# First layer of a Fourier mixer: the 128 wide outputs computed ahead of the 64 wide ones

**Trace summary.** How to read it: one execution, slowest core, us unless ns; L and a number is a source line. 1 busy time by engine, 2 the same in 40 slices (tenths; PEclk the granted TensorE clock), 3 DMA queues, 4 the chain that set the end, 5 groups by cost and what they waited for, 6 DMA issues and landing times.

```text
span 599.0 us, 16834 instructions; the slowest of 8 cores (593.3 to 599.0 us)
## 1 busy us (share of the span) xinstructions
PE 571.1 (95%) x6702; PEld 472.1 (79%) x6702; DVE 482.4 (81%) x937; ACT 421.9 (70%) x844; POOL 374.7 (63%) x481
## 2 busy tenths in 40 slices
PE   6969999999999999999999899999999999999795
PEld 5967777779998677769999677777999777776794
DVE  2745777789998688889999678888999778887797
ACT  5844777767776588877778478886777656666574
POOL 2018766723568977750567987771456997773397
PEclk9969999999999999999999999999999999999799
DMA  8953343201774544430687344450477310000155
GB/s 226 275 135 101 115 122 111 71 2 54 223 244 153 167 124 123 144 102 3 203 241 244 112 152 126 128 155 8 130 238 236 111 57 21 22 21 9 37 193 194
DMA packets 40426, 76.88 MB, mean 128 GB/s; under 512 B 6710, under 2 KB 12572, under 8 KB 40348
## 3 DMA queue, kind: packets, MB, share of 16 engines
q1 hardware_dynamic: 40192, 75.73, 41.1%
q10 hardware_dynamic: 156, 0.07, 0.0%
HBM read 45.08 MB, written 25.17 MB: 117 GB/s over the span
## 4 chain that ended last, share of the span: by engine, by line
PE 78%; DVE 9%; POOL 5%; ACT 3%; DMA 3%; issue 2%; SPq 0%; POOLq 0%; ACTq 0%
PE banks L612 12%; PE banks L647 11%; PE banks L542 10%; PE banks L605 7%; PE banks L570 5%; PE banks L640 5%; PE banks L678 3%; PE banks L574 3%; PE banks L576 3%; PE banks L575 3%; PE banks L680 3%; PE banks L679 3%; PE banks L653 3%; PE banks L692 2%; PE banks L693 2%; PE banks L694 2%
## 5 line engine op out<-in xcount | busy, mean ns | idle before, releaser
L492 POOL TENSOR_TENSOR ring<-ring,above 128x252 f32<-128x252 f32 x72 | 48.5, 673 | 103.8 <-DVE ring L1117 103.6
L483 POOL TENSOR_TENSOR imag_rest<-xs,inputs 96x512 f16<-96x512 f32 (+2 forms) x68 | 75.5, 1111 | 45.2 <-ACT inputs L804 37.0
L1077 DVE SCALAR_TENSOR_TENSOR banks<-banks,scaled,above 128x768 f32<-128x768 f32 (+1 forms) x60 | 60.7, 1012 | 53.2 <-ACT above L822 53.2
L476 POOL CAST inputs<-xs 96x1024 f16<-96x1024 f32 x60 | 62.0, 1033 | 50.2 <-DVE xs L1054 50.2
L822 ACT ACTIVATE above<-banks,scaled 128x768 f32<-128x768 f32 (+1 forms) x60 | 53.4, 890 | 44.1 <-PE banks L647 44.1
L678 PE MATMUL banks<-gh_high,zt 128*128 128x128 f16 x384 | 70.9, 222 | 5.8 <-DVE zt L1100 5.8
L486 POOL TENSOR_TENSOR inputs<-xs,inputs 96x512 f16<-96x512 f32 (+2 forms) x68 | 75.7, 1112 | 0.0
L542 PE MATMUL banks<-fx_scaled,xt 128*128 128x128 f32 x576 | 75.0, 276 | 0.0
L679 PE MATMUL banks<-gh_rest,zt 128*128 128x128 f16 x384 | 70.9, 222 | 0.0
L680 PE MATMUL banks<-gh_low,zt 128*128 128x128 f16 x384 | 70.9, 222 | 0.0
L542 PEld LDWEIGHTS banks<-fx_scaled,xt 128*128 128x128 f32 x576 | 69.3, 192 | 0.6
(11 more groups left out here) (186 smaller groups left out, 1957.0 us busy)
## 6 DMA issues: line engine op xcount, KB each, us to landing
xt<-x SPq DMA_DIRECT2D x47, 512.0 KB, 4.1
ring<-x SPq DMA_DIRECT2D x72, 256.0 KB, 3.9
out<-ring SPq DMA_DIRECT2D x72, 256.0 KB, 2.8
out<-xt SPq DMA_DIRECT2D x24, 256.0 KB, 2.0
inputs<-imag_rest SPq DMA_DIRECT2D x56, 96.0 KB, 2.1
xt<-x SPq DMA_DIRECT2D x2, 256.0 KB, 3.9
zt<-w SPq DMA_DIRECT2D x1, 192.0 KB
zt<-w SPq DMA_DIRECT2D x1, 144.0 KB
```

Of the source, the lines that this page charges most:

```text
L476: nc.gpsimd.tensor_copy(high[k % 2][0:C, :, 0:m * P], xs[k % 2][:, :, 0:m, :].rearrange("c r k m -> c r (k m)")).then_inc(x_high, 1)
L483: nc.gpsimd.tensor_tensor(imag_rest[k % 2][:, 0:m * P], imag, high[k % 2][0:C, 1, 0:m * P], ALU.subtract).then_inc(imag_ready, 1)
L1077: nc.vector.scalar_tensor_tensor(d, d, lam[n % 2], above[:, 0:m, :], ALU.add, ALU.min).then_inc(z_ready, 1)
```

**Starting point.**

| | before |
| --- | --- |
| time, median of 3 runs | 603.0 us (602.77 to 603.83) |
| the profiled execution: its time, its span | 600.81 us, 599.0 us |
| spans of the 8 cores | 593.3 to 599.0 us |
| TensorE busy | 571.1 us, 95% of the span |
| VectorE busy | 482.4 us, 81% |
| ScalarE busy | 421.9 us, 70% |
| GpSimd busy | 374.7 us, 63% |
| TensorE's share of the chain that ended last | 78% |
| TensorE busy in 180 to 230 us, in the steps | 47.85 us of 50 us, granted clock 1.00 |

**Reference program.**

```python
xs = jnp.fft.rfft2(x, axes=(1, 2)).reshape(B, H, W // 2 + 1, 8, 96)   # x: 4 x 128 x 128 x 768, f32
xr, xi = jnp.real(xs), jnp.imag(xs)
o1r = relu(einsum('bxyhi,hio->bxyho', xr, w1[0]) - einsum('bxyhi,hio->bxyho', xi, w1[1]) + b1[0])
o1i = relu(einsum('bxyhi,hio->bxyho', xi, w1[0]) + einsum('bxyhi,hio->bxyho', xr, w1[1]) + b1[1])
o2r = einsum('bxyho,hoi->bxyhi', o1r, w2[0]) - einsum('bxyho,hoi->bxyhi', o1i, w2[1]) + b2[0]
o2i = einsum('bxyho,hoi->bxyhi', o1i, w2[0]) + einsum('bxyho,hoi->bxyhi', o1r, w2[1]) + b2[1]
z = softshrink(o2r, 0.01) + 1j * softshrink(o2i, 0.01)
out = jnp.fft.irfft2(z.reshape(B, H, W // 2 + 1, 768), s=(H, W), axes=(1, 2)) + x
```

**Modification.** Stage C computes `t1` first and `t2` second, and signals after each as before. ReLU and rest are taken in the same order. In chunk 0, bank 2 goes to `t1` and bank 5 to `t2`. The wait that guards a bank used late by the previous image's stage F goes with its bank: chunk 0 waits for the one before `t2`, chunk 1 for the one before `t1`, which is now its first matmul.

```diff
             if k == LAST - 1:
                 return bank(0), bank(1)
-            return bank(5 if k == 0 else 3), bank(2)
+            return (bank(2), bank(5)) if k == 0 else (bank(3), bank(2))
...
+                if k == 1 and n:
+                    pe.wait_ge(evened, n * GROUPS)
                 for q, (w, v) in enumerate(terms):
                     if q == 2 and is_packed(k):
                         pe.wait_ge(packed[k % 2], packed_count(n, k))
+                    last = nc.tensor.matmul(t1_bank[:, 0:m * P], w[:, 0:P], v[:, 0:m * P],
+                                            start=q == 0, stop=q == len(terms) - 1)
+                last.then_inc(c_done, 1)
+                if k == 0 and n:
+                    pe.wait_ge(evened, n * GROUPS - 1)
+
+                for q, (w, v) in enumerate(terms):
                     for o, first, end in t2_halves(k):
                         last = nc.tensor.matmul(t2_bank[o, 0:(end - first) * P], w[:, P:P + O_ROW],
                                                 v[:, first * P:end * P],
                                                 start=q == 0, stop=q == len(terms) - 1)
-                last.then_inc(c_done, 1)
-                if k <= 1 and n:
-                    pe.wait_ge(evened, n * GROUPS - 1 + k)
-                for q, (w, v) in enumerate(terms):
-                    last = nc.tensor.matmul(t1_bank[:, 0:m * P], w[:, 0:P], v[:, 0:m * P],
-                                            start=q == 0, stop=q == len(terms) - 1)
                 last.then_inc(c_done, 1)
...
                 act.wait_ge(c_done, 2 * (n * NCH + k) + 1)
+                nc.scalar.activation(t1_high[k % 2][:, 0:m * P], t1_bank[:, 0:m * P], ACT.Relu).then_inc(o_high, 1)
+                act.wait_ge(c_done, 2 * (n * NCH + k) + 2)
                 cols = slice(0, first_half(k) * P)
                 nc.scalar.activation(t2_high[k % 2][:, cols], t2_bank[:, cols], ACT.Relu).then_inc(o_high, 1)
-                act.wait_ge(c_done, 2 * (n * NCH + k) + 2)
-                nc.scalar.activation(t1_high[k % 2][:, 0:m * P], t1_bank[:, 0:m * P], ACT.Relu).then_inc(o_high, 1)
...
+                        rest_t1(n, k + 1)
                         rest_t2(n, k + 1)
+                        continue
+
+                    if k + 1 < NCH:
                         rest_t1(n, k + 1)
-                        continue
-
-                    if k + 1 < NCH:
                         rest_t2(n, k + 1)
-                        rest_t1(n, k + 1)
```

More of the change, by code:

```diff
@@ L1058, in rest_t2 @@
                 t2_bank = o_banks(k)[1]
-                dve.wait_ge(o_high, 2 * (n * NCH + k) + 1)
+                dve.wait_ge(o_high, 2 * (n * NCH + k + 1))
                 cols = slice(0, first_half(k) * P)
                 nc.vector.scalar_tensor_tensor(t2_rest[k % 2][:, cols], t2_bank[:, cols], 0.0, t2_high[k % 2][:, cols],
-                                               ALU.max, ALU.subtract)
+                                               ALU.max, ALU.subtract).then_inc(o_ready, 1)
             def rest_t1(n, k):
                 m = len(CHUNKS[k])
-                dve.wait_ge(o_high, 2 * (n * NCH + k + 1))
+                dve.wait_ge(o_high, 2 * (n * NCH + k) + 1)
                 nc.vector.scalar_tensor_tensor(t1_rest[k % 2][:, 0:m * P], o_banks(k)[0][:, 0:m * P], 0.0,
-                                               t1_high[k % 2][:, 0:m * P], ALU.max, ALU.subtract).then_inc(o_ready, 1)
+                                               t1_high[k % 2][:, 0:m * P], ALU.max, ALU.subtract)
             def shrink(n, k):
```

**After the run.** Change in run time: -1.1%.

| | before | after |
| --- | --- | --- |
| time, median of 4 runs each | 603.41 us (602.77 to 605.95) | 596.97 us (596.37 to 599.31) |
| span of the slowest core, one profiled execution | 599.0 us | 594.9 us |
| TensorE busy | 571.1 us, 95% | 565.0 us, 95% |
| VectorE busy | 482.4 us | 481.2 us |
| ScalarE busy | 421.9 us | 422.2 us |

The ratio after to before is 0.9887, 95% interval 0.9862 to 0.9912: faster by 1.1%, 6.4 us. The other engines do the same work in the same busy time within 1.2 us. TensorE lost 6.1 us of busy time between the two slowest cores shown here, and 4.6 us as a mean of all eight (568.9 to 564.3 us), with the same 6702 matmuls.

The account below looks back on a forecast made before the run. TensorE was taken to set the time inside a step. One switch of four saved, 0.10 us in each of 4 x 17 chunks, gives 6.8 us, about 6 after waits: 603.0 - 6 = 597.0 us, range 592 to 600.5.

Parts of the forecast that it names:

- The price of a switch: TensorE's passages between full, half-column and half-row matmuls: each costs 0.10 us extra, read from distances between starts.
- The direct switch: Half-width straight to 64-row matmuls, seen in no row: expected to cost 0.10 us too; if free, about 591 us.
- The sum: One switch fewer in each of 4 images x 17 chunks, 0.10 us each: 6.8 us, about 6 us after waits.
- the swallowing: TensorE's waits at the image starts were to absorb some of the 6.8 us, leaving about 6 us.
- The evictions: ScalarE and VectorE: evictions keep their lengths, end with the shorter one, both ready sooner after the last first-layer matmul.
- The strongest way to the other side: ScalarE and VectorE wait for wide outputs; TensorE waits 0.15 us a step in about 50: 610 us; slower, chance 0.06.
- The moved wait: The wait for the third bank stands behind a wait for the spectrum at an image's start; should cost nothing.

Follow-up runs that it names:

- the last series: The unchanged kernel after, 624.04 us, ratio 0.9938 to the kernel before, run together with the kernel after using the old eviction order, 623.18 us, ratio 0.9921.

**Why the prediction was right.**

**Forecast of the time.** It was 597.0 us within 592 to 600.5; the measured median is 596.97 us against 603.41 us for the kernel before, ratio 0.9887 (0.9862 to 0.9912). The main cause is the one that was named: TensorE sets the time within a step, and in most steps it now changes three times, not four, between matmuls over the whole array, over half of its columns and over half of its rows. A step became 0.10 us shorter, 5.06 to 4.96 us. With one wide matmul put back between the half-width and the 64-row ones, all else of TensorE's order as after but for the first chunk's banks and waits, and the evictions as before, four changes were back, the step was 5.06 us again and the ratio to the kernel before was 0.9997 (0.9974 to 1.0021).

**The price of a switch.** It was read as 0.10 us from two distances between starts. With the first layer's terms interleaved, wide and half-width matmuls in turn, a step had eight more switches and was 0.90 us longer, so 0.11 us each, and the whole kernel took 59.2 us more than with the new order uninterleaved on the same chip; 57 us had been forecast.

**The direct switch.** That going from half-width straight to 64-row matmuls would cost about as much as any other switch was an assumption, as the kernel before never does it. The trace after bears it out: from the first of the last three half-width pairs to the 64-row ones it is 0.42 us, as long as it was to full-array work before the change. Were it free, the gain would have been about twice as large. The Trainium skill, TensorEngine Tiling (Array Packing), section Key Properties, says that a change of the tiling mode, and not just of the tile, drains TensorE. The trace agrees with a price on the change of mode alone: the three remaining switches each cost about 0.1 us, while half-width pairs on both halves of the array follow one another every 0.11 to 0.12 us, what 256 columns of a full-array matmul take (512 take 0.22 us).

**The sum.** It was 68 chunks x 0.10 us = 6.8 us, with part swallowed by waits at the image starts, so 6 us. Measured were 6.4 us, 5.3 to 8.3 us by the interval. This agreement is partly luck, as the count was too high. Of the 68 steps only 57 lose a switch: behind chunk 0's first layer no 64-row matmuls follow, and in seven steps full-array matmuls stand between the two layers. Those seven even grew by 0.09 to 0.10 us. In the traces the saving in TensorE's stream is 57 steps at 0.10 us less seven at 0.09 to 0.10 us, 5.2 us on every core, or a ratio of 0.9914. That lies just outside the interval of the result (0.9862 to 0.9912) and inside those of three later runs with TensorE's new order on two chips (0.9891 to 0.9927, 0.9913 to 0.9962 and 0.989 to 0.9952). What made up the rest of the 6.4 us is not shown. Nor is the swallowing shown to be worth its 0.8 us: TensorE's waits for the spectrum grew from 2.3 to 2.6 us on every core, and those for the packing DMA from 2.0 to 2.4 us as a mean of the eight cores, with single cores from 0.7 to 3.9 us.

**The evictions.** These are ScalarE's ReLU and VectorE's rest for each group of outputs, the wide group now first. One point missed: both groups' evictions were to end sooner after the last first-layer matmul. They do not. These are the rows of ScalarE and VectorE in one step after; TensorE starts its first 64-row pair, and so has finished issuing the first layer, at 239.73.

```profile
239.09 0.79 ACT L838 ACTIVATE zt<-banks 128x768 f16<-128x768 f32 x1
239.32 0.67 DVE L1058 TENSOR_TENSOR xs<-xs,banks 96x504 f32<-96x504 f32 x1
239.78 0.58 ACT L815 ACTIVATE t_high<-banks 128x512 f16<-128x512 f32 x1
239.91 1.02 DVE L1092 SCALAR_TENSOR_TENSOR zt<-zt,banks 128x384 f16<-128x384 f16 x2
...
240.25 0.38 ACT L818 ACTIVATE t_high<-banks 128x256 f16<-128x256 f32 x1
...
240.85 0.68 DVE L1071 SCALAR_TENSOR_TENSOR t_rest<-banks,t_high 128x512 f16<-128x512 f32 x1
...
241.45 0.41 DVE L1065 SCALAR_TENSOR_TENSOR t_rest<-banks,t_high 128x256 f16<-128x256 f32 x1
```

The last rest ends at 241.86, 2.13 us after 239.73. In a step of the kernel before:

```profile
240.89 0.34 PE L653 MATMUL banks<-b_pair,bias_ones 64*128 64x384 f16 x2
```

```profile
242.24 0.68 DVE L1067 SCALAR_TENSOR_TENSOR t_rest<-banks,t_high 128x512 f16<-128x512 f32 x1
```

There it ended at 242.92, 2.03 us after 240.89. VectorE comes to the rests only when it is nearly done with the previous chunk's `zt` (L1092, 239.91 to 240.93), so it sets when they start, and the order of the two is of no weight. It costs nothing, as the next stage C starts only at 242.84 after the change, 0.98 us later than the rests end. The runs say the same in times. The new order of evictions alone, with TensorE's old order, gave 0.999 (0.9977 to 1.0003) of the kernel before. With TensorE's new order, new and old evictions gave 0.9938 (0.9913 to 0.9962) and 0.9921 (0.989 to 0.9952) in one series, on a chip at a mean granted clock of 0.93.

**The strongest way to the other side** was that ScalarE would now wait longer for the first layer and pass that on, for 610 us. It waits less: 7.8 us for the first layer in place of 16.3. In the rows above it comes straight from the `zt` eviction (239.09 to 239.88) and finds the wide outputs computed. The moved wait for the bank that the previous image's stage F used late does not show among TensorE's waits.

**What is open.** What goes on in the 0.1 us of a switch isn't separated: TensorE emptying and weights that can't be loaded ahead fit the rows alike. Why the seven steps with f32 matmuls between the layers grew isn't either. In a series at a mean granted clock of 0.93 the kernel after stood at 0.9938 of the kernel before, and in the runs of the result, at 0.99, at 0.9887. In the execution profiled at 0.93, three steps of the second image took 1.6 us more than at the full clock; whether the clock takes back part of the gain as a rule wasn't settled.

**What to carry to other kernels.**

Where TensorE sets the time, count how often its instruction stream changes between full-array, half-column and half-row matmuls, and lay half-column and half-row blocks next to each other: here each change costs 0.10 to 0.11 us, as much as 256 columns of streaming. Count only the places where nothing else stands between the blocks; here it was 57 of 68. Read it from distances between starts and from weight loads that begin together with their matmul, not from the busy share, which counts most of such a gap as busy. An order of evictions on engines with slack matters only if some wait of the bounding engine ends on it.

**What the runs showed of the hardware that was not expected.**

- The change straight from half-column to half-row matmuls costs the same 0.1 us as the one from half-column back to the full array (0.42 us in both cases from the first of three pairs to the next start); it isn't two changes, 0.2 us, nor free.
- In the steps shown, the weight load for the first matmul behind a switch is not done ahead. The loader stands idle for 0.16 to 0.42 us, and the load and its matmul have the same start within 0.01 us. Within full-array work of different row counts (96, 98 and 128 rows) loads are done ahead and nothing extra is paid.
- The same kernel can be 4% slower at a lower granted clock: the kernel before takes 603.4 us at a mean of 0.99 in the runs of the result, and 627.2 and 628.1 us at 0.93 on the two chips of the experiments. Whether that lies in the chip or in its state at the time, no run shows. The loss lies mostly outside the steps. Between the last chunk's stage C and the next image's first one, with stages E, F and A, the kernel after takes 62.8 us each of three times on the slowest core of the result's profile, and 70.89, 71.35 and 71.60 us when profiled again in the last series: 25 of the 28 us by which the two spans differ (594.9 and 622.9 us). A stretch of it in that last series (us, TensorE busy and other engines, then the granted clock, DMA share and GB/s):

```profile
130.00:187.00 57.00, 56.45 (x584) 53.50 (x583) 50.82 (x98) 39.64 (x77) 24.96 (x38) 0.85 0.54 155
```

In the result's profile, at the full clock of 2.4 GHz:

```profile
130.00:187.00 57.00, 56.44 (x678) 53.91 (x678) 55.27 (x113) 45.36 (x89) 30.64 (x48) 1.00 0.56 172
```

TensorE is busy throughout in both, and in the same 57 us it does 584 matmuls at a granted clock of 0.85 and 678 at 1.00.
